# ALiBi attention: queries and keys of a head group from one product, and a round's scores ahead of two transposes

## The diff under test

The weights are laid out so that one product makes, for each head of a group, 16 rows of queries and 16 rows of keys. One split makes a high and a low part of both. GpSimd copies the low part to `keys_both`, four transfers bring the high keys to the other half of each head's partitions there, and four more bring the high queries to the key rows of `high`. The product of the next group comes in step 0 and no longer in steps 3 and 4, and a round's scores come ahead of the step's two transposes. The side work of the sequence before is moved to other steps, as are the stores of `x` and GpSimd's own work.

```diff
+        high, low, keys_both = (sb(n, [P, 2, S], F32R) for n in ("high", "low", "keys_both"))
 @@ sync
+                for G in range(GROUPS):
+                    sp.wait_ge(high_out, G + 1)
+                    sp.wait_ge(low_copied, G + 1)
+                    for j in range(HG):
+                        sp.dma_start(half_slot(keys_both, G, j, 0), half_slot(high, G, j, 1)).then_inc(keys_moved, 16)
+                    sp.wait_ge(keys_moved, 16 * HG * (G + 1))
+                    for j in range(HG):
+                        sp.dma_start(half_slot(high, G, j, 1), half_slot(high, G, j, 0)).then_inc(queries_moved, 16)
+                    if G % NG == 2 and G > NG:
+                        b = G // NG - 1
+                        sp.wait_ge(x_added, 2 * b + 2)
+                        sp.dma_start(outv[:, token_tiles(b), :], x[:, token_tiles(b), :]).then_inc(x_stored, 16)
 @@ gpsimd
+                def copy_low(G):
+                    pool.wait_ge(low_out, G + 1)
+                    if G >= 2:
+                        pool.wait_ge(scored, (G - 1) * GU)
+                    pool.tensor_copy(keys_both[:, G % 2, :], low[:, G % 2, :].bitcast(F32)).then_inc(low_copied, 1)
 @@ tensor
+                def queries_keys(G):
                     b, g = divmod(G, NG)
                     for c in range(DC):
-                        m = pe.matmul(ps_qk, w_qk[:, g, i, c, :], xT[:, c, b * S:(b + 1) * S],
+                        m = pe.matmul(ps_qk, w_qk[:, g, c, :], xT[:, c, b * S:(b + 1) * S],
                                       start=(c == 0), stop=(c == DC - 1))
-                def queries(G):
-                    if G >= 2:
-                        pe.wait_ge(normed, G - 1)
-                    product(G, 0).then_inc(q_made, 1)
-                def keys_of(G):
-                    pe.wait_ge(q_out, G + 1)
-                    product(G, 1).then_inc(k_made, 1)
                 def scores(k):
                     if k % GU == 0:
-                        pe.wait_ge(k_out, G + 1)
+                        pe.wait_ge(queries_moved, 16 * HG * (G + 1))
...
                 def step(n, G, at):
+                    if n % HG == 0 and n + HG < UNITS:
+                        scores(n + HG)
                     turn_probs(n)
                     turn_probs(n + 1)
-                    if n % HG == 0 and n + HG < UNITS:
-                        scores(n + HG)
                     if n % HG and n > HG:
                         mixes(n // HG - 1)
-                    if at == 2 and G > 0:
+                    if at == 0 and G + 1 < GROUPS:
...
+                        queries_keys(G + 1)
+                    if at == 2 and G > 0:
+                        pe.wait_ge(low_out, min(G + 2, GROUPS))
                         turn_back(G - 1)
-                    if at == 3 and G + 1 < GROUPS:
-                        queries(G + 1)
-                    if at == 4 and G + 1 < GROUPS:
-                        keys_of(G + 1)
 @@ scalar
-                    act.mul(q_hi[:, G % 2, :], ps_qk, scale).then_inc(q_hi_out, 1)
-                    act.mul(k_masked[:, :], ps_qk, lo_rows[:, 0:1]).then_inc(k_masked_out, 1)
+                    act.mul(high[:, G % 2, :], ps_qk, row_scale[:, 0:1]).then_inc(high_out, 1)
 @@ vector
-                    dve.scalar_tensor_tensor(q_lo[:, G % 2, :], ps_qk, scale, q_hi[:, G % 2, :].bitcast(F32),
-                                             ALU.mult, ALU.subtract).then_inc(q_out, 1)
-                    dve.tensor_tensor(k_split[:, G % 2, :], ps_qk, k_masked[:, :].bitcast(F32),
-                                      ALU.subtract).then_inc(k_out, 1)
+                    dve.scalar_tensor_tensor(low[:, G % 2, :], ps_qk, row_scale[:, 0:1], high[:, G % 2, :].bitcast(F32),
+                                             ALU.mult, ALU.subtract).then_inc(low_out, 1)
```

More of the change, by code:

```diff
@@ L955, in _ @@
                 sp.dma_start(w_out1[:, :, :], ins["w_out1"].rearrange("(c p) k -> p c k", p=P)).then_inc(out_loaded, 16)
-                sp.dma_start(w_qk[:, :, :, :, :], ins["w_qk"].rearrange("g a (c p) m -> p g a c m", p=P)).then_inc(out_loaded, 16)
+                sp.dma_start(w_qk[:, :, :, :], ins["w_qk"].rearrange("g (c p) m -> p g c m", p=P)).then_inc(out_loaded, 16)
                 sp.dma_start(lo_rows[:, :], ins["lo_rows"]).then_inc(out_loaded, 16)
@@ L1394, in attend_and_route @@
         biases = sb("biases", [P, H1, S])
-        q_hi, q_lo = sb("q_hi", [P, 2, S], F32R), sb("q_lo", [P, 2, S], F32R)
-        k_masked, k_split = sb("k_masked", [P, S], F32R), sb("k_split", [P, 2, S], F32R)
+        high, low, keys_both = (sb(n, [P, 2, S], F32R) for n in ("high", "low", "keys_both"))
+        row_scale = sb("row_scale", [P, 1])
         v_now = sb("v_now", [P, NG, QT, HG, SLOT])
@@ L1427, in attend_and_route @@
         far, biased, padded, v_staged = sem("far"), sem("biased"), sem("padded"), sem("v_staged")
-        q_made, k_made, q_hi_out, k_masked_out = sem("q_made"), sem("k_made"), sem("q_hi_out"), sem("k_masked_out")
-        q_out, k_out = sem("q_out"), sem("k_out")
+        row_scaled, qk_made, high_out, low_out, low_copied = (
+            sem(n) for n in ("row_scaled", "qk_made", "high_out", "low_out", "low_copied"))
+        keys_moved, queries_moved = sem("keys_moved"), sem("queries_moved")
         scored, maxed, exped, turned = sem("scored"), sem("maxed"), sem("exped"), sem("turned")
@@ L1469, in token_tiles, with half_slot @@
             return slice(b * QT, (b + 1) * QT)
+        def half_slot(t, G, j, h):
+            at = j * SLOT + h * HD1
+            return t[at:at + HD1, G % 2, :].bitcast(F32)
         def pair_tokens(b, h):
@@ L1480, in _ @@
                 outv = out.rearrange("b (t p) d -> p (b t) d", p=P)
-                for b in range(B):
-                    sp.wait_ge(x_added, 2 * b + 2)
-                    sp.dma_start(outv[:, token_tiles(b), :], x[:, token_tiles(b), :]).then_inc(x_stored, 16)
+                for G in range(GROUPS):
[10 more added lines that the diff above has]
+                        sp.dma_start(outv[:, token_tiles(b), :], x[:, token_tiles(b), :]).then_inc(x_stored, 16)
+                sp.wait_ge(x_added, 2 * B)
+                sp.dma_start(outv[:, token_tiles(B - 1), :], x[:, token_tiles(B - 1), :]).then_inc(x_stored, 16)
                 sp.wait_ge(x_stored, 16 * B)
@@ L1515, in _ @@
                 pool.memset(v_now[:, :, :, :, :], 1.0).then_inc(padded, 1)
+                pool.memset(ones[:, :], 1.0).then_inc(made, 1)
+                pool.iota(expert_int[:, :], pattern=[[1, E1]], base=0, channel_multiplier=0).then_inc(made, 1)
+                pool.iota(token_int[:, :], pattern=[[P, NT]], base=0, channel_multiplier=1).then_inc(made, 1)
+                copy_low(0)
                 pool.wait_ge(padded, 1)
@@ L1518, in _ @@
                     stage_values(G)
-                pool.memset(ones[:, :], 1.0).then_inc(made, 1)
-                pool.iota(expert_int[:, :], pattern=[[1, E1]], base=0, channel_multiplier=0).then_inc(made, 1)
-                pool.iota(token_int[:, :], pattern=[[P, NT]], base=0, channel_multiplier=1).then_inc(made, 1)
                 pool.wait_ge(made, 3)
@@ L1527, in _ @@
                 pool.wait_ge(made, 6)
[L1528 to L1536, removed]
+                for G in range(GROUPS):
+                    if G + 1 < GROUPS:
+                        copy_low(G + 1)
+                    if G >= 1 and G + NG - 1 < GROUPS:
+                        stage_values(G + NG - 1)
+                    if G in (1, 3):
+                        w, hi, lo = weights[G // 2]
+                        pool.wait_ge(first_hi, G + 1)
+                        pool.tensor_tensor(lo[:, :, :], w[:, :, :], hi[:, :, :].bitcast(F32), ALU.subtract)
+                    if G >= NG and G % NG == 2:
+                        send_rows(G // NG - 1)
+                send_rows(B - 1)
                 pool.wait_ge(sent, 16 * 2 * NT)
@@ L1540, in _ @@
             def _(pe):
-                def product(G, i):
+                def queries_keys(G):
                     b, g = divmod(G, NG)
                     for c in range(DC):
-                        m = pe.matmul(ps_qk, w_qk[:, g, i, c, :], xT[:, c, b * S:(b + 1) * S],
+                        m = pe.matmul(ps_qk, w_qk[:, g, c, :], xT[:, c, b * S:(b + 1) * S],
                                       start=(c == 0), stop=(c == DC - 1))
-                    return m
-                def queries(G):
-                    if G >= 2:
-                        pe.wait_ge(normed, G - 1)
-                    product(G, 0).then_inc(q_made, 1)
-                def keys_of(G):
-                    pe.wait_ge(q_out, G + 1)
-                    product(G, 1).then_inc(k_made, 1)
+                    m.then_inc(qk_made, 1)
                 def scores(k):
@@ L1565, in scores @@
                     q = tile(k) * P
-                    for qs, r0 in ((q_hi, SLOT), (q_lo, HD1)):
+                    for qs, r0 in ((high, SLOT), (low, HD1)):
```

(105 more changed lines are left out.)

## What the kernel has to compute

```python
q, k, v = split(x @ W_qkv)                   # 16 heads of 16
s = q @ k.T / sqrt(16) + slopes[h] * (j - i) # causal: j <= i
y = softmax(s) @ v
x = x + y.reshape(...) @ W_o                 # then the norm and the router of the 8 experts
```

## The kernel as it stood

| what | us |
|---|---|
| median of 3 runs | 1927.13 (1925.3 to 1927.97) |
| the profiled execution's own time | 1929.56 |
| its span | 1927.8 |
| TensorE busy in the span | 1755.5 (91%) |
| VectorE, ScalarE, GpSimd busy | 1112.3, 888.5, 734.4 |
| TensorE busy in 1290 to 1370 us, within the ALiBi stage | 69.69 of 80 |
| VectorE, ScalarE, GpSimd busy there | 55.06, 57.62, 10.56 |

### Profiler output for the unedited kernel

How to read it: one execution, slowest core, us unless ns; L and a number is a source line. 1 busy time by engine, 2 the same in 40 slices (tenths; PEclk the granted TensorE clock), 3 DMA queues, 4 the chain that set the end, 5 groups by cost and what they waited for, 6 DMA issues and landing times. The chain is left out here.

```text
span 1927.8 us, 31429 instructions
## 1 busy us (share of the span) xinstructions
PE 1755.5 (91%) x11478; PEld 1452.8 (75%) x11478; DVE 1112.3 (58%) x2739; ACT 888.5 (46%) x1868; POOL 734.4 (38%) x612
## 2 busy tenths in 40 slices
PE   6899999999999799999999999868988886699997
PEld 3678788788887688888888888745555554598987
DVE  3776677677777654444444444546766765344453
ACT  3666666666666232223222222227656664122221
POOL 2544544544554434434343444320110102155454
PEclk8899999999999799999999999979979997799999
DMA  6200000000000332222232221110000001334331
GB/s 177 83 1 2 1 1 2 2 1 2 2 2 1 103 99 77 78 80 86 85 85 85 85 85 61 34 44 2 12 12 24 24 12 42 100 102 105 92 101 22
DMA packets 87135, 97.16 MB, mean 50 GB/s; under 512 B 17727, under 2 KB 65216, under 8 KB 86984
## 3 DMA queue, kind: packets, MB, share of 16 engines
q1 hardware_dynamic: 72644, 83.26, 13.7%
q0 software_dynamic: 7296, 8.47, 2.2%
q10 hardware_dynamic: 7044, 3.43, 0.7%
HBM read 78.43 MB, written 17.47 MB: 50 GB/s over the span
## 5 line engine op out<-in xcount | busy, mean ns | idle before, releaser
L318 POOL TENSOR_TENSOR l_probs<-l_probs,l_inverses 128x512 f32<-128x512 f32 x256 | 260.7, 1040 | 294.6 <-DVE l_inverses L793 294.6
L1211 POOL TENSOR_TENSOR e_scaled<-e_gate,e_weight 128x512 f32<-128x512 f32 x132 | 170.7, 1294 | 344.7 <-ACT e_gate L1142 339.8
L1311 DVE TENSOR_TENSOR e_hidden<-psum,e_scaled 128x512 f32<-128x512 f32 x132 | 91.3, 691 | 317.9 <-POOL e_scaled L1211 317.7
L1142 ACT ACTIVATE e_gate<-psum 128x512 f32<-128x512 f32 x132 | 78.9, 598 | 401.7 <-PE psum L1023 401.7
L780 DVE TENSOR_REDUCE l_neg_max<-psum 128x2 f32<-128x1024 f32 x128 | 156.5, 1223 | 82.2 <-PE psum L478 81.7
L639 ACT ACTIVATE l_probs<-psum,l_neg_max 128x512 f32<-128x512 f32 x256 | 175.1, 698 | 1.4 <-DVE l_neg_max L780 1.3
L648 ACT CAST l_probsT_hi<-psum 128x512 fp32r<-128x512 f32 x256 | 139.4, 596 | 74.8 <-PE psum L486 74.6
L786 DVE TENSOR_TENSOR l_probsT_lo<-psum,l_probsT_hi 128x512 fp32r<-128x512 f32 x256 | 163.7, 675 | 11.5 <-ACT l_probsT_hi L648 11.3
L1023 PE MATMUL psum<-e_xT_hi,e_w_hi 128*128 128x512 f32 x528 | 166.6, 397 | 1.9 <-DVE e_hidden L1311 1.9
L1023 PE MATMUL psum<-e_xT_lo,e_w_hi 128*128 128x512 f32 x528 | 167.4, 398 | 0.0
L1023 PE MATMUL psum<-e_xT_hi,e_w_lo 128*128 128x512 f32 x528 | 165.8, 395 | 0.0
(11 more groups left out here) (289 smaller groups left out, 4224.7 us busy)
## 6 DMA issues: line engine op xcount, KB each, us to landing
e_weight<-comb_dram SPq DMA_DIRECT2D x264, 128.0 KB, 2.9
w<-in_w SPq DMA_DIRECT2D x16, 1024.0 KB, 5.9
e_w_raw<-in_w_gu SPq DMA_DIRECT2D x33, 256.0 KB, 3.3
dispatched_dram<-l_UT SPq DMA_DIRECT2D x8, 650.0 KB, 6.4
rows<-dispatched_dram SPq DMA_DIRECT2D x8, 650.0 KB, 8.6
e_w_raw<-in_w_d SPq DMA_DIRECT2D x33, 128.0 KB, 3.4
x<-in_hidden SPq DMA_DIRECT2D x4, 512.0 KB, 4.9
l_w_o<-in_w_o ACTq DMA_DIRECT2D x1, 2048.0 KB, 14.1
```

What stands on the lines that cost most here:

```text
L318: pool.tensor_tensor(probs[:, q, :], probs[:, q, :], inverses[:, k % 4, i:i + 1].to_broadcast([P, S]), ALU.mult).then_inc(scaled, 1)
L1211: pool.tensor_tensor(scaled[:, u, :], gate[:, u, :], weight[:, n % 4, :], ALU.mult).then_inc(scaled_done, 1)
```

## Measured

New time over old: 1.0053, so slower.

The changed kernel takes 1937.92 us (median of 12 runs, 1930.87 to 1942.14) against 1927.33 us for the kernel before (12 runs): a ratio of 1.0053, interval 1.0038 to 1.0068. It is slower by about 10 us, where 26 us of gain were forecast.

The account below looks back on a forecast made before the run. TensorE was taken to bound the steady ALiBi stage: 2.5 to 3 us gained a group, less 1.5 to 2 us waiting, about 18 us over fifteen groups, or 40 with quicker issues; 26 us taken, so 1901 us, range 1880 to 1925.

Parts of the forecast that it names:

- One product less, and 40 to 45 us if nothing obstructs it: TensorE, steady ALiBi stage: dropping one projection product and a wait gains 2.5 to 3 us a group over fifteen groups.
- the wait between the products: TensorE, each group: 0.32 us idle for the query split between the two projection products, claimed to go.
- The transfers take more than half of it back: TensorE, steady groups: scores wait for splits, copy and two transfer batches, 1.5 to 2 us a group.
- the chain from product to scores: From product's end to scores: 2.5 us for splits and GpSimd copy, twice 3.3 us for transfer batches, about 9 us.
- the steps that hide it: TensorE work between the product's end, 3.7 us into a group, and the scores needing it, about 11 us in.
- At the start I counted nothing: Start of the ALiBi stage: moves queue behind the expert weights' loads, so no gain was counted there.
- Early scores hide half a microsecond of waits for copies: TensorE, each group: scores ahead of the transposes hide perhaps half a microsecond of waits for copies.
- The other side I named, slow transfers or a delayed copy and 1942 us: Transfers need 2.5 us each or GpSimd's copy is late; 4 us wait a group; slower by over 0.2%: chance 0.10.

## Afterwards

### Why the prediction was wrong

The main cause of the measured outcome is the early scores, a round's scores ahead of the step's two transposes, which were forecast as a small gain. With only the scores put back behind the two transposes the changed kernel took 1911.65 instead of 1937.92 us, 26 us less; with only the scores put ahead the kernel before took 1950.06 instead of 1926.98 us, 23 us more. The transfers cost 15 to 29 us besides, with early or with late scores (those behind the transposes); of that loss the forecast had allowed for 22 to 30 us. Neither loss alone makes the kernel slower than before: with early scores and no transfers it took 1922.57 us (ratio 0.9985, interval 0.9965 to 1.0004), with transfers and late scores 1911.65 us. Together they cost more than the rest of the change brings.

- **One product less, and 40 to 45 us if nothing obstructs it: the total came out, its terms did not.** Without the transfers and with late scores the kernel took 1882.41 us, 44.6 us less than the kernel before; that is all the rest of the change, the moved side work included. The 2.5 to 3 us forecast for a group held half a microsecond for the early scores, which turned out a cost. The other two terms, 1.98 us for the product and 0.32 us for the wait between the products, make 34.5 us over fifteen groups. A group without side work fell by 2.06 us, from 17.18 to 15.12 us. What filled the sum were the groups with side work (one fell from 25.63 to 18.58 us), at a mean granted clock of 0.95 instead of 0.92 over fourteen groups. So it is in part luck that 44.6 us lies in the range.
- **The transfers take more than half of it back: right in kind, and in size partly by luck.** I put the chain from product to scores at about 9 us, the steps that hide it at 7.3 us, and the loss at 1.5 to 2 us a group, 22 to 30 us, all of it waiting. With late scores the chain took 10.0 us and the steps 9.2 us, so TensorE waited 0.76 us in a plain group, and 14.6 us for all groups but the first. The copy took 0.61 us, not 1 us. The transfers cost 29.2 us all the same (1911.65 against 1882.41). The two profiles are 30.6 us apart: 11.7 us more idle time in fourteen groups, 9.9 us slower matmuls there, 5.2 us at the start of the stage (42.0 against 36.8 us from the first product to the first turn back), and 3.8 us ahead of the stage that no run explains. At the start I counted nothing, as the moves would queue behind the weight loads. In the changed kernel the issue of those loads was over at 1281.0 us, and the first batch, issued at 1285.4 us, waited for the copy instead.
- **Early scores hide half a microsecond of waits for copies: this is the step that failed.** The waits for copies did shrink, in the changed kernel from 20.4 to 7.6 us. But I looked at that wait alone and not at what the scores themselves wait for. A round's scores fill all four score banks, so they wait for the last maximum of the round before. Before the change TensorE did two tiles' transposes in that time, and its matmuls never waited there. Ahead of the transposes they wait 53.6 us in the stage. VectorE can't help: its next copy needs the transposes that stand behind the waiting scores, and it idles 69.8 us for them (15.9 before). The two engines work by turns where they overlapped. In place of half a microsecond gained, the order alone made a group without side work in the kernel before 3.3 us longer, 20.48 instead of 17.18 us.
- **The other side I named, slow transfers or a delayed copy and 1942 us: near in time, wrong in cause.** With the transfers taken out and the early scores kept the kernel still took 1922.57 us, no better than the kernel before within the interval. In the changed kernel the waits on transfers behind the start of the stage come to 8.8 us in all, not 4 us a group.

By way of late scores without transfers, the steps from the kernel before to the changed one are 44.6 us gained, 29.2 us lost to the transfers and 26.3 us to the order, 10.9 us slower in all. They close by construction, as each is a difference of two measured times on one path; on the other path the order costs 40.2 us and the transfers 15.4 us. The runs of the result gave 10.6 us.

The hand-over shows in VectorE's timeline in the changed kernel, in the round whose scores start at 1349.49 us:

```profile
1348.18 0.28 DVE L1857 COPY a_probsT<-psum 128x128 f32<-128x128 f32 x1
1348.39 0.55 DVE L1849 CUSTOM_DVE_ANT_0 a_probs<-psum,a_biases 128x384 f32<-128x384 f32 x1
...
1348.87 0.55 DVE L1849 CUSTOM_DVE_ANT_0 a_probs<-psum,a_biases 128x384 f32<-128x384 f32 x1
...
1349.35 0.08 DVE L1849 DVE_READ_ACCUMULATOR2_ANT a_neg_max<- 128x1 f32 x1
1350.51 0.56 DVE L1857 COPY a_probsT<-psum 128x384 f32<-128x384 f32 x1 [1.07 <-PE psum L1601]
```

TensorE had finished its mixes at 1348.32 us and stood until the last maximum was out at 1349.43; then VectorE stood 1.07 us until scores and transposes had run. The transposes behind those scores had been ready since 1348.46 us: ScalarE's exponentials were done at 1348.30 and both copies out of the banks that they write at 1348.46. With the scores put back behind the transposes, the same round runs without either gap, VectorE's row first:

```profile
1355.42 0.55 DVE L1857 COPY a_probsT<-psum 128x384 f32<-128x384 f32 x1
```

```profile
1354.62 0.85 PE L1601 MATMUL psum<-ident,a_probs 128*128 128x128 f32 x6 [0.24 <-DVE a_probsT L1857]
1355.56 0.39 PE L1590 MATMUL psum<-a_keys_both,a_high 32*128 32x256 f32 x4
```

The Trainium skill, "PSUM — Partial Sum Buffer", section "Engine vs sequencer instructions", says that matmuls start and complete in program order. The trace agrees: ready from 1348.46 us on, the transposes stayed behind the scores that started at 1349.49 us. The runs price that order at 23 to 40 us. The Trainium skill, "Perfetto Trace Analysis", section "Optimization Strategy", says that the same gap repeating on the engine that should be saturated can mean that there isn't enough SBUF or PSUM for the next tile. Here the repeating gap of 0.76 to 1.31 us ends with the reader of the last score bank, which fits; but with the same four banks the gap is gone once the scores stand behind the transposes, and no run here gave the scores more banks.

### What to carry to other kernels

Before an instruction is moved ahead on an in-order engine, ask what it waits for at its new place, not only which waits behind it will shrink; work that stood in front of it may have been hiding that wait and feeding the engine it waits for. When a change bundles a saving and a reorder, price each alone, on the kernel with and without the other: here the change without early scores and transfers was worth 44.6 us, and the bundle lost 10.6.

### What the runs showed of the hardware

TensorE's matmuls became slower with the transfers, and not with its idle time as such. Over the same fourteen groups the four kernels with one product a group show:

| kernel | idle us | busy us | mean granted clock |
|---|---|---|---|
| late scores, no transfers | 28.8 | 215.98 | 0.95 |
| early scores, no transfers | 59.1 | 217.01 | 0.93 |
| late scores, transfers | 40.5 | 225.91 | 0.91 |
| early scores, transfers | 59.8 | 227.13 | 0.89 |

Early scores bring 19.3 to 30.2 us of idle time and about 1 us of slower matmuls. The transfers bring about 10 us of slower matmuls, at 11.7 us more idle time or at 0.7. With late scores and transfers, five of the nine falls of the clock in that stretch, from 2.4 to 1.2 GHz, came within a wait on transfers or at most 0.7 us behind it; three other such waits passed without a fall. One of the five, the wait first, then the stretches ahead of the fall and behind it (the granted clock stands third from the end):

```profile
1439.43 0.80 PE L1590 MATMUL psum<-a_keys_both,a_high 32*128 32x512 f32 x4 [2.94 <-DMA a_high<-a_high]
```

```profile
1424.60:1438.30 13.70, 10.65 (x121) 6.77 (x119) 8.86 (x46) 9.07 (x22) 6.00 (x8) 1.00 0.24 77
1438.30:1445.10 6.80, 5.67 (x48) 3.92 (x48) 3.58 (x14) 2.94 (x6) 0.00 (x0) 0.50 0.03 8
```

It is not shown whether these waits bring the clock down or something else about the transfers does; the kernels without transfers also score other data, and each row is one execution.
